# A transformer layer on eight cores: four slots instead of two for residuals, x1 and outputs, and other units for the first layernorm

## What was changed

The residual chunks get a ring of four, and x1 is completed in place in it: the second addition writes `xresb`, the store reads it, and a chunk is loaded once the store that last read its slot has landed. The first four loads are issued together; after that the load of unit U + 2 still follows the store of unit U. In the FFN `x1b` and `outst` have four slots, four loads of x1 are issued at the start, and each further one four outputs ahead, behind the store of an output. TensorE's wait on a bank of the down projection is for the first VectorE operation, which reads the bank, and no longer for the second. For group 0 the layernorm loads are issued at units 18, 20, 30, 36, the statistics run at units 24, 28, 35, 41 and the transposes at 29, 33, 40, 46.

```diff
-WO_ST = {19: 0, 25: 1, 34: 2, 43: 3}
-WO_TP = {23: 0, 32: 1, 41: 2, 50: 3}
+WO_LD = {18: 0, 20: 1, 30: 2, 36: 3}
+WO_ST = {24: 0, 28: 1, 35: 2, 41: 3}
+WO_TP = {29: 0, 33: 1, 40: 2, 46: 3}
...
-                for U in range(2):
+                for U in range(4):
                     load_residual(e, U)
             for U in (units_of(S - 1) if S else ()):
                 store_x1(e, U)
-                load_residual(e, U + 2)
+                if U >= 2:
+                    load_residual(e, U + 2)
...
     def load_residual(e, U):
         tt, og = unit_tile(U)
-        if U >= 2:
-            e.wait_ge(s_o1, U - 1)
-        e.dma_start(xresb[:, U % 2, :],
-                    dx[tt * P:(tt + 1) * P, og * 512:(og + 1) * 512]).then_inc(s_ldxr[U % 2], 16)
+        if U >= 4:
+            e.wait_ge(s_stx1[U % 4], 16 * (U // 4))
+        e.dma_start(xresb[:, U % 4, :],
+                    dx[tt * P:(tt + 1) * P, og * 512:(og + 1) * 512]).then_inc(s_ldxr[U % 4], 16)
...
     def residual(e, U):
         tt, og = unit_tile(U)
+        xr = xresb[:, U % 4, :]
         if U == 0:
             e.wait_ge(s_bo, 16)
-        e.wait_ge(s_ldxr[U % 2], 16 * (U // 2 + 1))
-        e.tensor_add(xresb[:, U % 2, :], xresb[:, U % 2, :],
-                     bout_sb[:, og * 512:(og + 1) * 512]).then_inc(s_xb, 1)
+        e.wait_ge(s_ldxr[U % 4], 16 * (U // 4 + 1))
+        e.tensor_add(xr, xr, bout_sb[:, og * 512:(og + 1) * 512]).then_inc(s_xb, 1)
         e.wait_ge(s_wo, U + 1)
-        if U >= 2:
-            e.wait_ge(s_stx1[U % 2], 16 * (U // 2))
         e.wait_ge(s_xb, U + 1)
-        e.tensor_add(o1st[:, U % 2, :], unit_bank(U)[:, :], xresb[:, U % 2, :]).then_inc(s_o1, 1)
+        e.tensor_add(xr, unit_bank(U)[:, :], xr).then_inc(s_o1, 1)
...
         if r >= 128:
-            e.wait_ge(s_od, 2 * (16 * tg + r - 128 + 1))
+            e.wait_ge(s_od, 2 * (16 * tg + r - 128) + 1)
...
                     e.wait_ge(s_dn, o + 1)
-                    if o >= 2:
-                        e.wait_ge(s_stout[sl], 16 * (o // 2))
-                    e.scalar_tensor_tensor(outst[:, sl, :], pa[n % NBANK][:, :], hs2c[:, ts:ts + 1],
+                    if o >= 4:
+                        e.wait_ge(s_stout[ts], 16 * (o // 4))
...
-                    e.wait_ge(s_ldx1b[sl], 16 * (o // 2 + 1))
+                    e.wait_ge(s_ldx1b[ts], 16 * (o // 4 + 1))
                     e.wait_ge(s_od, 2 * o + 1)
-                    e.tensor_add(outst[:, sl, :], outst[:, sl, :], x1b[:, sl, :]).then_inc(s_od, 1)
+                    e.tensor_add(outst[:, ts, :], outst[:, ts, :], x1b[:, ts, :]).then_inc(s_od, 1)
...
+        def load_x1b(o):
+            tg, hg, ts = o // 16, (o // 4) % 4, o % 4
+            tt = 4 * tg + ts
+            if o >= 4:
+                e.wait_ge(s_od, 2 * (o - 3))
+            e.dma_start(x1b[:, ts, :],
+                        x1_scr[tt * P:(tt + 1) * P, hg * 512:(hg + 1) * 512]).then_inc(s_ldx1b[ts], 16)
+
+        for o in range(4):
+            load_x1b(o)
...
-                    o, tt, sl = 16 * tg + 4 * hg + ts, 4 * tg + ts, ts % 2
-                    if o >= 2:
-                        e.wait_ge(s_od, 2 * (o - 1))
-                    e.dma_start(x1b[:, sl, :],
-                                x1_scr[tt * P:(tt + 1) * P, hg * 512:(hg + 1) * 512]).then_inc(s_ldx1b[sl], 16)
+                    o, tt = 16 * tg + 4 * hg + ts, 4 * tg + ts
                     e.wait_ge(s_od, 2 * (o + 1))
                     e.dma_start(dout[tt * P:(tt + 1) * P, hg * 512:(hg + 1) * 512],
-                                outst[:, sl, :]).then_inc(s_stout[sl], 16)
+                                outst[:, ts, :]).then_inc(s_stout[ts], 16)
+                    if o + 4 < 64:
+                        load_x1b(o + 4)
```

More of the change, by code:

```diff
@@ L140, in _build @@
     s_bo = sem("s_bo")
-    s_ldxr = sems("s_ldxr", 2)
+    s_ldxr = sems("s_ldxr", 4)
     s_xb = sem("s_xb")
@@ L144, in _build @@
     s_o1 = sem("s_o1")
-    s_stx1 = sems("s_stx1", 2)
+    s_stx1 = sems("s_stx1", 4)
     s_ldx1 = sems("s_ldx1", 2)
@@ L163, in _build @@
     s_od = sem("s_od")
-    s_ldx1b = sems("s_ldx1b", 2)
-    s_stout = sems("s_stout", 2)
+    s_ldx1b = sems("s_ldx1b", 4)
+    s_stout = sems("s_stout", 4)
     BASE = 16512
@@ L187, in _build @@
     hacc = at("hacc", 112, [P, 512], F32)
-    x1b = at("x1b", 114, [P, 2, 512], F32)
+    x1b = at("x1b", 114, [P, 4, 512], F32)
     xbuf = at("xbuf", 128, [P, 2, DM], F32)
@@ L210, in _build @@
     wring0 = at("wring0", 180, [P, 4096], BF16)
-    xresb = at("xresb", 188, [P, 2, 512], F32)
-    o1st = at("o1st", 192, [P, 2, 512], F32)
+    xresb = at("xresb", 188, [P, 4, 512], F32)
     bout_sb = at("bout_sb", 196, [P, DM], F32)
-    outst = at("outst", 192, [P, 2, 512], F32)
+    outst = at("outst", 188, [P, 4, 512], F32)
     ds_sb = at("ds_sb", 196, [P, DM], F32)
@@ L653, in store_x1 @@
         e.dma_start(x1_scr[tt * P:(tt + 1) * P, og * 512:(og + 1) * 512],
-                    o1st[:, U % 2, :]).then_inc(s_stx1[U % 2], 16)
+                    xresb[:, U % 4, :]).then_inc(s_stx1[U % 4], 16)
     def out_pass(e, U, dc):
@@ L714, in out_sync @@
                 load_residual(e, U + 2)
-            if U in WO_ST:
-                if WO_ST[U] == 0:
+            if U in WO_LD:
+                if WO_LD[U] == 0:
                     e.wait_ge(s_nm, 3 * 4 * FC)
-                    for i in range(2):
-                        e.wait_ge(s_stx1[i], 16 * 8)
-                ln2_load(e, WO_ST[U])
+                    for i in range(4):
+                        e.wait_ge(s_stx1[i], 16 * 4)
+                ln2_load(e, WO_LD[U])
         e.wait_ge(s_o1, 64)
         e.dma_start(ds_sb[:, :], dds[0:1, :].broadcast_to((P, DM))).then_inc(s_ds, 16)
-        for i in range(2):
-            e.wait_ge(s_stx1[i], 16 * 32)
+        for i in range(4):
+            e.wait_ge(s_stx1[i], 16 * 16)
     def ln2_load(e, tt):
@@ L908, in ffn_vector @@
                     o, n = 16 * tg + 4 * hg + ts, down_number(tg, hg, ts)
-                    sl = ts % 2
                     if o == 0:
@@ L916, in ffn_vector @@
                     e.wait_ge(s_dn, o + 1)
-                    if o >= 2:
-                        e.wait_ge(s_stout[sl], 16 * (o // 2))
-                    e.scalar_tensor_tensor(outst[:, sl, :], pa[n % NBANK][:, :], hs2c[:, ts:ts + 1],
+                    if o >= 4:
+                        e.wait_ge(s_stout[ts], 16 * (o // 4))
+                    elif o == 0:
+                        for i in range(len(s_stx1)):
+                            e.wait_ge(s_stx1[i], 16 * (64 // len(s_stx1)))
+                    e.scalar_tensor_tensor(outst[:, ts, :], pa[n % NBANK][:, :], hs2c[:, ts:ts + 1],
                                            ds_sb[:, hg * 512:(hg + 1) * 512], ALU.add, ALU.mult).then_inc(s_od, 1)
-                    e.wait_ge(s_ldx1b[sl], 16 * (o // 2 + 1))
+                    e.wait_ge(s_ldx1b[ts], 16 * (o // 4 + 1))
                     e.wait_ge(s_od, 2 * o + 1)
-                    e.tensor_add(outst[:, sl, :], outst[:, sl, :], x1b[:, sl, :]).then_inc(s_od, 1)
+                    e.tensor_add(outst[:, ts, :], outst[:, ts, :], x1b[:, ts, :]).then_inc(s_od, 1)
     def ffn_scalar(e):
@@ L975, in ffn_sync @@
                 for ts in range(4):
-                    o, tt, sl = 16 * tg + 4 * hg + ts, 4 * tg + ts, ts % 2
-                    if o >= 2:
-                        e.wait_ge(s_od, 2 * (o - 1))
-                    e.dma_start(x1b[:, sl, :],
-                                x1_scr[tt * P:(tt + 1) * P, hg * 512:(hg + 1) * 512]).then_inc(s_ldx1b[sl], 16)
+                    o, tt = 16 * tg + 4 * hg + ts, 4 * tg + ts
                     e.wait_ge(s_od, 2 * (o + 1))
                     e.dma_start(dout[tt * P:(tt + 1) * P, hg * 512:(hg + 1) * 512],
-                                outst[:, sl, :]).then_inc(s_stout[sl], 16)
-        for sl in range(2):
-            e.wait_ge(s_stout[sl], 16 * 32)
+                                outst[:, ts, :]).then_inc(s_stout[ts], 16)
+                    if o + 4 < 64:
+                        load_x1b(o + 4)
+        for ts in range(4):
+            e.wait_ge(s_stout[ts], 16 * 16)
     def prog_tensor(e):
```

## What the kernel has to compute

```python
# x: (8, 2048, 2048) f32; 32 heads of 64; Wqkv (2048, 6144), Wout (2048, 2048)
x = x + attention(layernorm(x)) @ Wout + b_out      # causal, rotary on 32 of 64 channels; this sum is x1
y = layernorm(x)
g = y @ ((gate_w - 128) * gate_scale[:, None]).T    # gate_w, up_w (8192, 2048), integers 0..255
u = y @ ((up_w   - 128) * up_scale[:, None]).T
x = x + (silu(g) * u) @ ((down_w - 128) * down_scale[:, None]).T   # down_w (2048, 8192)
```

## Baseline

| | |
|---|---|
| measured time | 4401.71 us |
| the profiled execution: its time, its span | 4420.15 us, 4418.6 us (slowest core; the others from 4369.4) |
| PE (TensorE matmul) busy | 4138.2 us, 94% |
| DVE (VectorE) busy | 1733.8 us, 39% |
| ACT (ScalarE), POOL (GpSimd) busy | 1023.2 us, 485.3 us |
| L919 DVE, offset and scale of an output, x64 | 748 ns each, 630.2 us idle before it, ended by L839 on PE |
| L839 PE, down matmuls, x4096 | 907.3 us, 56.4 us idle before them, 56.1 us of that ended by L923 on DVE |
| L824 PE, gate and up matmuls, x8192 | 1803.7 us, 11.1 us idle before them |
| L670 PE, output projection outside attention, x912 | 204.7 us, 14.2 us idle before them |

### Profiler output for the unedited kernel

How to read it: one execution, slowest core, us unless ns; L and a number is a source line. 1 busy time by engine, 2 the same in 40 slices (tenths; PEclk the granted TensorE clock), 3 DMA queues, 4 the chain that set the end, 5 groups by cost and what they waited for, 6 DMA issues and landing times.

```text
span 4418.6 us, 54141 instructions; the slowest of 8 cores (4369.4 to 4418.6 us)
## 1 busy us (share of the span) xinstructions
PE 4138.2 (94%) x19552; PEld 1817.3 (41%) x19552; DVE 1733.8 (39%) x2474; ACT 1023.2 (23%) x1120; POOL 485.3 (11%) x823
## 2 busy tenths in 40 slices
PE   4699999999988899999999999999999999999997
PEld 2244333333333344444444444443444444444443
DVE  3324776677754444442114443003444102444211
ACT  1102777777771001110001110001111000111000
POOL 0000121211220001111011111010011010111100
PEclk8899999999999999999999999998899999999998
DMA  6121332223346575445565554555445556544464
GB/s 163 58 39 49 76 75 70 68 70 77 77 90 164 150 195 172 147 151 152 165 191 167 165 153 143 171 173 167 138 151 152 152 162 178 153 152 153 149 179 122
DMA packets 274051, 594.01 MB, mean 134 GB/s; under 512 B 15360, under 2 KB 15360, under 8 KB 269312
## 3 DMA queue, kind: packets, MB, share of 16 engines
q0 software_dynamic: 211856, 436.27, 34.3%
q1 hardware_dynamic: 61936, 154.27, 12.6%
HBM read 372.41 MB, written 33.55 MB: 92 GB/s over the span
## 4 chain that ended last, share of the span: by engine, by line
PE 82%; DMA 10%; DVE 4%; ACT 2%; issue 2%; SPq 1%; DVEq 0%; ACTq 0%
PE pa L824 40%; PE pa L839 17%; PE pf L390 10%; PE pa L289 6%; DMA x1b<-x_scr 4%; PE sAB L449 3%; PE oA L470 3%; DMA xresb<-x 3%; PE oB L470 2%; ACT eb L508 2%; DVE bnst L250 1%; DMA rs<-oc 1%; DVE outst L923 1%; DMA x1buf<-x_scr 1%; DMA xbuf<-x 1%
## 5 line engine op out<-in xcount | busy, mean ns | idle before, releaser
L839 PE MATMUL pa<-wring,h_sb 128*128 128x512 bf16 x4096 | 907.3, 385 | 56.4 <-DVE outst L923 56.1
L824 PE MATMUL pa<-xn2f_a,wring 128*128 128x512 bf16 x4096 | 916.3, 388 | 5.9 <-DVE outst L923 4.5
L824 PE MATMUL pa<-xn2f_b,wring 128*128 128x512 bf16 x4096 | 887.4, 379 | 5.2 <-DVE outst L923 5.2
L508 ACT ACTIVATE eb<-sAB,consts 128x1024 bf16<-128x1024 f32 (+3 forms) x640 | 667.7, 1077 | 221.1 <-PE sAB L449 162.6
L932 ACT ACTIVATE sil<-gl,gs_sb 128x512 f32<-128x512 f32 x256 | 183.3, 722 | 2135.8 <-DVE gl L873 2135.7
L839 PEld LDWEIGHTS pa<-wring,h_sb 128*128 128x128 bf16 x4096 | 404.1, 99 | 557.4 <-issue 90.5
L824 PEld LDWEIGHTS pa<-xn2f_a,wring 128*128 128x128 bf16 x4096 | 407.3, 100 | 510.8 <-issue 102.2
L824 PEld LDWEIGHTS pa<-xn2f_b,wring 128*128 128x128 bf16 x4096 | 400.8, 98 | 489.5 <-issue 8.9
L390 PE MATMUL pf<-xnf,wqk 128*128 128x512 bf16 x2048 | 493.1, 380 | 0.0
L880 DVE TENSOR_TENSOR usb<-pa,hsr 128x512 f32<-128x512 f32 x256 | 176.9, 691 | 472.3 <-PE pa L824 472.3
L873 DVE TENSOR_TENSOR gl<-pa,hsr 128x512 f32<-128x512 f32 x256 | 175.7, 691 | 441.7 <-PE pa L824 441.7
(11 more groups left out here) (62 smaller groups left out, 1945.8 us busy)
## 6 DMA issues: line engine op xcount, KB each, us to landing
wring<-wg_t POOLq DMA_DIRECT2D x128, 1024.0 KB, 5.4
wring<-wu_t POOLq DMA_DIRECT2D x128, 1024.0 KB, 5.4
wring<-wd_t POOLq DMA_DIRECT2D x128, 1024.0 KB, 5.6
tab<-rope_t SPq DMA_DIRECT2D x64, 512.0 KB, 3.5
xbuf<-x SPq DMA_DIRECT2D x16, 1024.0 KB, 5.8
wqk<-wqk_t POOLq DMA_DIRECT2D x16, 1024.0 KB, 9.6
rs<-oc SPq DMA_DIRECT2D x128, 128.0 KB, 2.3
xresb<-x SPq DMA_DIRECT2D x64, 256.0 KB, 4.7
```

The source lines that it names most:

```text
L508: e.activation(eb[:, n % NEB, :, o:512], sAB[n % 2][:, :, o:512], AF.Exp, bias=C_NEG4, scale=C_8TH).then_inc(s_ex, 1)
L824: ins = e.matmul(pa[n % NBANK][:, :], w[:, dc, j * P:(j + 1) * P], xn2f[tg % 2][:, dc, :], start=(dc == 0), stop=(dc == DC - 1))
L839: ins = e.matmul(pa[n % NBANK][:, :], h_sb[:, 8 * q8 + i, ts * P:(ts + 1) * P], w[:, i, :], start=(q8 == 0 and i == 0), stop=(q8 == 7 and ...
```

## Measured

The kernel now needs 3.0% less time.

The changed kernel takes 0.9695 of the time before (95% interval 0.9658 to 0.9731), which of 4401.71 us is 4267.5 us, or 134 us less; the prediction was 4296 us in a range from 4265 to 4335, so the result lies just inside its fast end. All times here are from runs in which neither half of the cores (cores 0 to 3, cores 4 to 7) was held at a lower TensorE clock for long, for the changed kernel 4259.26, 4261.77 and 4270.09 us; its other three, and one of six of the kernel before, took 4526 to 4730 us.

The account below looks back on a forecast made before the run. The prediction took TensorE, 94% busy, to bound every stage the change touches. It summed 66 (bank waits) + 14 (tail) + 18 (output projection) + 8 (clock) = 106 us, so 4296 us, in a range from 4265 to 4335 us.

Parts of the forecast that it names:

- All of the 66 us of bank waits come back: Down projection, gate and up: with loads four outputs ahead and earlier bank release, TensorE's 56.1 and 9.7 us of waits vanish.
- The tail, from the last down matmul to the end, loses 14 us: End of kernel: without loads before the last three outputs, the last addition starts near 4401 us instead of 4415.33 us.
- 18 us of waits in the output projection: Statistics six units behind their loads remove most of 14.2 us there and 10.3 us before the first transposes; 18 us taken.
- little from the ring of four: Output projection: the residual load still follows the store two units before, so the ring gives little; no separate size given.
- Fewer gaps return some 8 us of clock: Down stretch: TensorE's clock is 0.97 with gaps, full in gate and up without them; fewer gaps may return 8 us.
- The strongest way to the other side: After the attention: gapless TensorE gets clock 0.93 over 3000 us, losing 180 us, about 4475 us; slower by over 1%: 0.01.

## Afterwards

### Why the prediction was right

The forecast of about 106 us less held, with 134 us measured, and its mechanism is confirmed. The main cause of the gain: in the down projection TensorE no longer waits for banks that VectorE held until a chunk of x1 had been loaded. These waits were 65.8 us on the slowest profiled core, are gone after the change, and changing nothing but the moment at which a bank is released took the four down stages from 965.2 to 888.8 us (medians of the eight cores).

- *All of the 66 us of bank waits come back, because loads run ahead and banks are released earlier.* Right, and more than needed: either measure does it alone. Releasing the banks early with serial loads brought the down stages to 888.8 us, four slots and loads ahead with late release to 887.1 us, both together 887.0 us. Five banks leave time for the first operation on a bank even in the serial chain, and loads ahead make both operations quick.
- *The tail, from the last down matmul to the end, loses 14 us.* Right: 18.4 to 5.0 us, 13.4 us. Only the loads ahead do this; with the early release alone the tail stayed at 17.2 us, because the last outputs still waited for their loads one after another.
- *18 us of waits in the output projection, from statistics that no longer follow their loads at once, and little from the ring of four.* Right in cause, though the new tables put the statistics five to eight units behind their loads and not six. On the profiled core TensorE's waits in that stage fell from 37.2 to 20.1 us, by 17.1 us. Moving the layernorm's units alone shortened the stage from 292.6 to 260.2 us, as much as the whole change (262.1 us). With these units the ring did not show; the ring without them was not run.
- *Fewer gaps return some 8 us of clock.* This is the step that was mis-sized. The gain in length beyond the waits that went was 19 to 30 us in the FFN (the six cores of the kernel before whose clock never fell to 0.81, median 28 us), and on the slowest core 9 us in the output projection (26.3 us shorter with 17.1 us less waiting), where the clock behind the last attention step rose from 0.95 to 1.00. So the matmuls behind the gaps cost some 37 us, not 8. Most of that is half clock: while it multiplied at a granted clock of 0.50, TensorE lost 16 to 27 us a core in the FFN before and 0 to 2 us after, and in the output projection 11 to 13 us before and 2 to 4 us after. The prediction gives no working for its 8 us; its own reading, 0.97 over a down stretch of 245 us, would have made about 29 us for four such stretches. A run with matmuls of no use in the gaps, the releases and loads left as they were, confirms it: it was faster by 34 us (95% interval 26 to 42), 29 us of this in the FFN, where the stalls became only some 7 us shorter. The measured 134 us lie 28 us beyond the forecast, and this term, 29 us short, covers that.
- *The strongest way to the other side, a lower clock for a TensorE that never pauses.* It did not happen: in the profile after the change each stretch of the FFN stood at 1.00, and the cores' mean clock rose from between 0.971 and 0.979 to between 0.985 and 0.989. The 0.93 on which it rested was the mean of a stretch with some 155 us at 0.81 and nearly all of the rest at 1.00. Its price of 180 us has no working either; 3000 us of work at 0.93 instead of 1.00 would be some 225 us more.

### What to carry to other kernels

Release a PSUM bank after the operation that reads it, not after the last one of its output; here one moved wait brought the down stages to 888.8 us, as far as the four-slot buffers and the loads ahead did (887.1 us), and the chain of loads behind it then cost nothing until the very end. Find the end of the kernel separately, since there no next stage covers a chain of waits. And price a gap of TensorE by its length and by the slow matmuls after it: in this kernel, waits of some 66 us in the FFN cost about 93 us (medians of the eight cores).

The Trainium skill, page "DMA: Bandwidth & Descriptors", section "Rules for kernel authors", advises to issue a transfer early and wait for it late. The traces agree: VectorE waited 255.3 us in all for chunks of x1 when each load followed the output before, and not at all with loads four ahead.

### What the runs showed of the hardware

In the first down stage of the kernel before, the matmuls behind the idle gaps of 3.63 and 5.13 us began at a granted clock of 0.50 (1.2 of 2.4 GHz), with weight loads 0.43 us apart; in the changed kernel a down stage of 1024 matmuls takes 221.8 us, 0.217 us each. Not every gap does this: behind the one of 1.30 us there, and one of 3.25 us in the second down stage, the clock stayed at 1.00. The Trainium skill, page "TensorE: Matmul & The Clock Gate", section "HAM oscillation — how this bites in real kernels", says that a wait between bursts of matmuls can let the gate go back to half rate, and that each burst behind such a wait pays for it again; the traces agree in that the clock stood at 0.50 behind the gaps of 3.63 and 5.13 us. The Trainium skill, on the same page in section "Wait — 56ns, not 53.3ns?", has 426.7 and 215.7 ns between matmuls of 512 columns at the two levels; the traces agree with 0.43 and 0.217 us.

There was also a granted clock of 0.81, which is neither of the two levels. In the kernel before it lasted from about 3010 to 3165 us on cores 6 and 7, behind a down stage; with the banks released early it came on cores 4 and 5 in the last down stage, where TensorE had no wait at all (core 4):

```profile
4150.00:4200.00 50.00, 50.00 (x229) 22.40 (x227) 5.59 (x8) 0.00 (x0) 5.18 (x7) 0.98 0.60 191
4200.00:4250.00 50.00, 50.00 (x192) 20.73 (x191) 5.59 (x8) 0.00 (x0) 4.44 (x6) 0.81 0.54 156
```

That stage took 240.7 and 239.6 us there and 221.6 us on cores 0 to 3. So 0.81 does not need gaps, and what brings it on stays open.
